# An RWKV-6 layer with an FP4 feed-forward on one core: half-width attention levels, row-wide rounding, no fillers, down products in three one-pass terms

## The chip, the cores and the metric

The kernel runs on one core of one Trainium2 chip. The core has a matrix engine (TensorE, PE in the profile), a vector engine (VectorE, DVE), a scalar engine (ScalarE, ACT), GpSimd (POOL) and SyncE (SP), which here only starts transfers. Each engine works through its own queue of instructions in order and waits on semaphores that other engines raise. The metric is the time of one execution in microseconds, measured on the device.

## What is computed

A layer adds two branches to its input of 4 sequences of 1024 tokens with 256 channels. Both start from the same layer norm. Cut to what matters here:

```python
def attn(x):                               # RWKV-6, 4 heads of 64 channels
    dxa = shifted_by_one_token(x) - x
    lora_h = tanh((x + dxa * miu_x) @ A_lora)
    w_in, k_in, v_in, r_in, g_in = x + dxa * (lambda_ + lora_h @ B_lora)
    k, v, r, g = k_in @ Wk.T, v_in @ Wv.T, r_in @ Wr.T, silu(g_in @ Wg.T)
    decay = exp(-exp(td_miu + tanh(w_in @ td_A) @ td_B))
    # per head and token t, S is 64 x 64:
    #   y_t = r_t @ (S + u * k_t^T v_t);   S = decay_t[:, None] * S + k_t^T v_t
    return (group_norm(y) * gamma + beta) * g @ Wo.T

def fp4(x):                                # blocks of 16 along the last dimension
    scale = max(max(|block|) / 6, 1e-12)
    return nearest_of(0, .5, 1, 1.5, 2, 3, 4, 6)(|x| / scale) * sign(x) * scale

def ffn(x):                                # inner width 704
    h = silu(fp4(x) @ fp4(w_gate).T) * (fp4(x) @ fp4(w_up).T)
    return fp4(h) @ fp4(w_down).T

out = x + attn(layernorm(x)) + ffn(layernorm(x))
```

All data is float32.

## The kernel before

The 1024 tokens are cut into eight chunks of 128. Step s treats chunk s of all four sequences at once. Its code has two parts on every engine: `front(s)` (token shift, the five projections, and what is left of chunk s-1) and `levels(s)` (the attention inside the chunk, and the first half of the feed-forward of chunk s). Steps 2 to 6 run in a hardware loop; steps 0, 1 and 7 are written out, and `finish` does what is left of chunk 7. Each engine's order is written out by hand in these functions.

*Attention inside a chunk.* The decays between two tokens are products, so the 128 x 128 matrix of one head is built in seven levels with block sizes m = 1, 2, 4, ... 64. `level(n)` on TensorE multiplies, in pairs of blocks, the keys of the even block with the queries of the odd one into one of the two PSUM tiles `pair`; in between `rescale_queries` (VectorE) and `rescale_keys` (GpSimd) multiply one side by the decay of a block, so that level n+1 waits for both. Each matmul has 64 moving columns (the odd blocks of 128 tokens). `keep_level` (VectorE, a copy under a mask, for m up to 8) and `keep_block` (ScalarE, from 16 on) put the blocks into `att`. `recurrence` then multiplies queries by the state and `att` by the values.

*Feed-forward.* A chunk has four rows (one for each sequence) of two units, 8 units of 352 inner channels: row b is units 2b and 2b+1. `gate_up(u)` (TensorE) fills the only PSUM tile `gu` with twelve one-pass matmuls of 352 columns, where each operand has been split into a high part with fewer bits and the low rest (three products: high by high, high by low, low by high). `silu` (ScalarE) and `ffn_product` (VectorE) empty it, and the next `gate_up` waits for that product. `ffn_scale` and `ffn_round` (VectorE) round one unit: a reduce, a reciprocal, a normalise, then two instructions that need `hidden_abs` from ScalarE in between. `scale_hidden` (GpSimd) multiplies by the block's scale into `hx`. When both units of a row are there, `hidden_transposes(b)` (TensorE) turns the row into PSUM tile `ft`, `hidden(b)` (ScalarE) copies it to SBUF as `hxt`, and `down(b)` multiplies it by `wdn` in six float32 matmuls, two records each in the trace. `add_down` (VectorE) adds the result. Row 0's transposes close the levels; rows 1, 2 and 3 are treated in the front of the next step, row 3's transposes and down in its levels. The third row of the text is row 2.

*Fillers.* `keep_busy(step, 3)` issues three matmuls into an unused PSUM region behind levels 2, 3 and 4.

*The order around the change.* In the front VectorE goes through statistics of y, product and rounding of units 4 and 5 around the streams (`stream`: mixes of W, K, V, R, G), then `head_norm` and the decay tree; TensorE goes through recurrence, down 0, gate_up 4, transposes 1, down 1, gate_up 5, the key projection, transposes 2, `y_transposes`, down 2, gate_up 6, and the value, output, R and G projections with gate_up 7 between. GpSimd adds x to each stream (`add_x`) and normalises y (`y_centre`, `y_scale`) between its row scalings. In step 0 the two groups of transposed down weights are copied to `wdn` by ScalarE (`weight_copy`).

```python
            def down(step, b):
                pe.wait_ge(s_hxt, before(step, 4) + b + 1)
                for t in range(KT):
                    w = P if t < KT - 1 else REST
                    mm = pe.matmul(dn, hxt[0:w, t, :], wdn[0:w, t, :], start=(t == 0), stop=(t == KT - 1))
```

## Time and profile before

| | us |
|---|---|
| median of three runs (759.39 to 760.49) | 760.27 |
| span of the profiled execution, first to last instruction | 756.8 |
| TensorE busy | 661.7 (87%) |
| VectorE busy | 632.4 (84%) |
| GpSimd busy | 335.2 (44%) |
| ScalarE busy | 291.1 (38%) |
| down products, TensorE (L375, 384 records) | 96.1 |
| matmuls of the levels up to m = 32 (L412, 2880 records) | 69.1 |
| fillers (L358, 63 records) | 20.3 |
| mean granted TensorE clock | 0.978 |

The median is the time of whole executions; the span leaves out what lies before the first and behind the last instruction, 3.5 us. Busy sums overlap, since the engines work side by side. A matmul's duration in the trace holds its way through the array, so where TensorE works in a row its price is the distance from one start to the next. A clock of 1.00 is 2.4 GHz, 0.50 is 1.2 GHz.

### The profile page before, as it was taken

The numbers are of one execution on the slowest core, as the hardware profiler recorded it, in microseconds if no ns is written. First come the engines' busy times: TensorE is split into PE (matmuls) and PEld (weight loads), VectorE is DVE, ScalarE is ACT, GpSimd is POOL, SyncE is SP. The second block draws the span as 40 slices with busy tenths as digits, with TensorE's granted clock in tenths as the row PEclk, the third lists the DMA queues.
The fourth block names the chain that finished last, engine by engine and source line by source line (L and its number), as shares of the span: only waits on it lengthen the run. The fifth ranks groups of instructions, "written<-read, shape, count | busy, mean of one in ns | idle before, by whom it ended". The sixth has DMA issues, their size and how long they took to land.

```text
span 756.8 us, 17222 instructions
## 1 busy us (share of the span) xinstructions
PE 661.7 (87%) x6873; PEld 481.5 (64%) x6873; DVE 632.4 (84%) x1093; ACT 291.1 (38%) x508; POOL 335.2 (44%) x245
## 2 busy tenths in 40 slices
PE   0386669999999999999999999999999999999986
PEld 0143558567767677567766587567766587576765
DVE  1799887799888898799888898889888898889773
ACT  1133045432635326442535235342535226343312
POOL 2356354533453355533553354632554344722540
PEclk9979799999999999999999999999999999999999
DMA  6100000000000000010000100000000100000000
GB/s 196 64 0 29 2 1 3 1 28 3 30 1 1 29 3 29 0 29 3 29 1 1 29 3 29 1 29 2 30 0 1 29 3 30 1 0 2 31 1 28
DMA packets 14081, 13.77 MB, mean 18 GB/s; under 512 B 1920, under 2 KB 13760, under 8 KB 14016
## 3 DMA queue, kind: packets, MB, share of 16 engines
q1 hardware_dynamic: 14016, 12.79, 5.3%
q8 instruction: 54, 0.88, 0.5%
q14 instruction: 11, 0.09, 0.0%
HBM read 8.60 MB, written 4.19 MB: 17 GB/s over the span
## 4 chain that ended last, share of the span: by engine, by line
DVE 32%; issue 24%; PE 17%; POOL 17%; ACT 6%; SPq 2%; DMA 1%; POOLq 0%; DVEq 0%; ACTq 0%
POOL xx L1293 5%; POOL kk L1320 4%; PE pair L336 3%; PE ft L375 3%; DVE xx L993 3%; DVE dt L1045 2%; DVE att L1079 2%; DVE att L1081 2%; DVE hv L909 2%; POOL xv L1274 2%; DVE hv L1009 2%; PE pair L459 2%; DVE hsc L1017 2%; DVE rr L1060 1%; PE pair L462 1%
## 5 line engine op out<-in xcount | busy, mean ns | idle before, releaser
L1293 POOL TENSOR_TENSOR xx<-xx,xnt 128x1024 f32<-128x1024 f32 x32 | 71.7, 2239 | 83.8 <-DVE xx L993 83.8
L1302 POOL TENSOR_TENSOR raw<-hv,hsc 128x352 f32<-128x352 f32 x64 | 50.8, 793 | 111.9 <-DVE hv L911 111.9
L375 PE MATMUL ft<-wdn,raw 128*128 128x256 f32 (+1 forms) x384 | 96.1, 392 | 3.5 <-ACT raw L732 3.5
L350 PE MATMUL gu<-wgu_hi,xqt_hi 128*128 128x352 f32 x256 | 89.6, 350 | 10.2 <-DVE hv L1009 10.2
L1320 POOL TENSOR_TENSOR kk<-kk,dt 128x512 f32<-128x512 f32 x48 | 58.6, 1221 | 87.5 <-PE pair L412 76.6
L336 PE MATMUL pair<-xx,wproj 128*128 128x512 f32 x192 | 91.3, 621 | 6.0 <-POOL xx L1293 6.0
L711 ACT ACTIVATE sg<-gu 128x352 f32<-128x352 f32 x64 | 29.7, 464 | 146.1 <-PE gu L350 146.0
L412 PE MATMUL pair<-rr,kk 64*64 64x64 f32 (+1 forms) x2880 | 69.1, 228 | 18.7 <-DVE bon L1214 9.9
L375 PEld LDWEIGHTS ft<-wdn,raw 128*128 128x128 f32 (+1 forms) x384 | 68.3, 189 | 25.6 <-issue 14.0
L350 PE MATMUL gu<-wgu_hi,xqt_lo 128*128 128x352 f32 x256 | 82.6, 323 | 0.0
L350 PE MATMUL gu<-wgu_lo,xqt_hi 128*128 128x352 f32 x256 | 82.5, 322 | 0.0
L412 PEld LDWEIGHTS pair<-rr,kk 64*64 64x64 f32 (+1 forms) x2880 | 59.4, 139 | 31.5 <-issue 15.7
L336 PEld LDWEIGHTS pair<-xx,wproj 128*128 128x128 f32 x192 | 36.0, 197 | 60.8 <-issue 60.8
L993 DVE SCALAR_TENSOR_TENSOR xx<-pair,vec,dxt 128x512 f32<-128x512 f32 x80 | 55.4, 743 | 19.9 <-PE pair L325 19.9
L350 PEld LDWEIGHTS gu<-wgu_hi,xqt_hi 128*128 128x128 f32 x256 | 48.0, 188 | 28.1 <-DVE hv L1009 19.6
L719 ACT ACTIVATE hmg<-hv 128x352 bf16<-128x352 f32 x64 | 31.7, 496 | 60.5 <-DVE hv L905 60.4
L909 DVE SCALAR_TENSOR_TENSOR hv<-hmg,hv 128x352 f32<-128x352 bf16 x64 | 48.4, 757 | 7.7 <-ACT hmg L719 7.5
L911 DVE SCALAR_TENSOR_TENSOR hv<-hmg,hv 128x352 f32<-128x352 bf16 x64 | 49.3, 770 | 2.2
L350 PEld LDWEIGHTS gu<-wgu_lo,xqt_hi 128*128 128x128 f32 x256 | 48.2, 188 | 0.2
L350 PEld LDWEIGHTS gu<-wgu_hi,xqt_lo 128*128 128x128 f32 x256 | 48.1, 188 | 0.0
L905 DVE SCALAR_TENSOR_TENSOR hv<-hv,hsc 128x352 f32<-128x352 f32 x64 | 45.1, 705 | 2.2
L1060 DVE TENSOR_TENSOR rr<-rr,dt 128x512 f32<-128x512 f32 x48 | 42.4, 883 | 4.2 <-PE pair L402 3.9
(146 smaller groups left out, 1341.4 us busy)
## 6 DMA issues: line engine op xcount, KB each, us to landing
xl<-in_x SPq DMA_DIRECT2D x8, 512.0 KB, 3.8
out<-raw SPq DMA_DIRECT2D x8, 512.0 KB, 2.8
raw<-in_w_gu SPq DMA_DIRECT2D x1, 1408.0 KB, 9.5
wproj<-in_w_proj SPq DMA_DIRECT2D x1, 1280.0 KB, 6.4
raw<-in_w_dn SPq DMA_DIRECT2D x1, 704.0 KB, 10.1
wblora<-in_b_lora SPq DMA_DIRECT2D x10, 32.0 KB, 1.8
walora<-in_w_lora SPq DMA_DIRECT2D x1, 160.0 KB, 3.0
wtdb<-in_td_b SPq DMA_DIRECT2D x2, 64.0 KB, 2.2
```

The source lines that it names most:

```text
L336: mm = pe.matmul(to[:, h * N:(h + 1) * N], wproj[:, w, k, h * P:(h + 1) * P], xx[:, f, k, :], start=(k == 0), stop=(k == HALVES - 1))
L350: mm = pe.matmul(gu[:, part * 512:part * 512 + HI], xs[:, k, b * L:(b + 1) * L], ws[:, k, c0:c0 + HI], start=(n == 0), stop=(n == len(term ...
L375: mm = pe.matmul(dn, hxt[0:w, t, :], wdn[0:w, t, :], start=(t == 0), stop=(t == KT - 1))
L412: mm = pe.matmul(to[keys, c0:c0 + HS].rearrange("p (n m) -> p n m", m=m), kk[rows, hb, keys], odd, start=True, stop=True)
L905: return v.scalar_tensor_tensor(to, blocks, factor, bcast(over, BLOCK), ALU.mult, ALU.mult)
L909: v.scalar_tensor_tensor(blocks, binade, FLAT, blocks, ALU.max, ALU.add).then_inc(dve_own, dve_did.one())
L911: return v.scalar_tensor_tensor(blocks, binade, FLAT, blocks, ALU.max, ALU.subtract, reverse1=True)
L993: ins = v.scalar_tensor_tensor(xx[:, f, h, :], src[:, h * N:(h + 1) * N], lam, dxt[:, h, :], ALU.add, ALU.mult)
L1060: v.tensor_tensor(r, r, bcast(over, m), ALU.mult).then_inc(s_rup, 1)
L1293: pool.tensor_tensor(x3, x3, xnt0, ALU.add).then_inc(s_xx, 1)
L1302: pool.tensor_tensor(blocked(to), hidden_blocks(u), bcast(hsc[:, u % 2, 0, :], BLOCK), ALU.mult).then_inc(s_hx, 1)
L1320: pool.tensor_tensor(k, k, bcast(over, m), ALU.mult).then_inc(s_kup, 1)
```

## The change

Four things, in one edit.

1. The levels treat the two halves of 64 tokens apart: matmuls have 32 moving columns, every level has 32 of them (64 records), and the masks and masked copies are half as wide. The blocks inside a half go to `near`; `keep_far` on ScalarE gathers, for the second half, its own keys and those of the first half in `far`, and `vlow` is a copy of the values with zeros for the second half.
2. Scale and round run once a row (704 channels) behind the products of both units, and so do `hidden_abs` and `scale_hidden`.
3. `keep_busy` and its calls are gone.
4. The down product uses one-pass matmuls on high and low parts, 18 for 6. The low parts of the row come from VectorE (`hidden_low`), for which `down` now waits, and the low parts of the weights from VectorE in step 0 (`weight_low_down`), for which TensorE waits there.

The core of the diff:

```diff
@@ TensorE
-            def keep_busy(step, n):
-                pe.wait_ge(s_hxt, before(step, 4))
-                for _ in range(n):
-                    pe.matmul(ft[:, 0:N], wgu_hi[:, 0, 0:P], xqt_hi[:, 0, :], start=True, stop=True)
             def hidden_transposes(step, b):
-                pe.wait_ge(s_hx, before(step, 8) + 2 * b + 2)
+                pe.wait_ge(s_hx, before(step, 4) + b + 1)
...
             def down(step, b):
-                pe.wait_ge(s_hxt, before(step, 4) + b + 1)
-                for t in range(KT):
+                pe.wait_ge(s_hlo, before(step, 4) + b + 1)
+                terms = [(hxt_hi, ws, t) for t in range(KT) for ws in (wdn_hi, wdn_lo)] + [(hxt_lo, wdn_hi, t) for t in range(KT)]
+                for n, (hs, ws, t) in enumerate(terms):
                     w = P if t < KT - 1 else REST
-                    mm = pe.matmul(dn, hxt[0:w, t, :], wdn[0:w, t, :], start=(t == 0), stop=(t == KT - 1))
+                    mm = pe.matmul(dn, hs[0:w, t, :], ws[0:w, t, :], start=(n == 0), stop=(n == len(terms) - 1))
...
                 for hb in range(HBS):
-                    for keys in ((slice(0, HS), slice(HS, L)) if hb else (slice(0, L),)):
+                    for half in (slice(0, HS), slice(HS, L)):
                         for q in range(2):
                             rows = slice(q * HS, q * HS + HS)
-                            odd = rr[rows, hb].rearrange("p (n two m) -> p n two m", two=2, m=m)[:, :, 1, :]
+                            odd = rr[rows, hb, half].rearrange("p (n two m) -> p n two m", two=2, m=m)[:, :, 1, :]
...
                         for t in (slice(0, HS), slice(HS, L)):
-                            mm = pe.matmul(to[t, q * HS:(q + 1) * HS], att[:, q * HBS + hb, t], vv[:, n, q], start=False, stop=(q == 1))
+                            keys, values = (far, vv) if t.start else (near, vlow)
+                            mm = pe.matmul(to[t, q * HS:(q + 1) * HS], keys[:, q * HBS + hb, :], values[:, n, q], start=False, stop=(q == 1))
@@ ScalarE
+            def keep_far(step):
+                act.wait_ge(s_keep, before(step, KEPT) + 2)
+                act.copy(far[HS:P], near[HS:P]).then_inc(act_own, act_did.one())
+                act.wait_ge(s_lev, through(step, 7))
...
+                act.copy(vlow[0:HS], pair[0][0:HS].rearrange("p (n q j) -> p n q j", q=2, j=HS)).then_inc(act_own, act_did.one())
                 act.copy(vv[:], pair[0][:].rearrange("p (n q j) -> p n q j", q=2, j=HS)).then_inc(s_v, 1)
@@ VectorE
+            def hidden_low(step, b):
+                v.wait_ge(s_hxt, before(step, 4) + b + 1)
...
+                v.tensor_tensor(hxt_lo[:, 0:KT - 1, :], ft[:, 0:(KT - 1) * P].rearrange("p (t n) -> p t n", n=P),
+                                hxt_hi[:, 0:KT - 1, :].bitcast(F32), ALU.subtract).then_inc(dve_own, dve_did.one())
+                v.tensor_tensor(hxt_lo[0:REST, KT - 1, :], ft[0:REST, (KT - 1) * P:KT * P], hxt_hi[0:REST, KT - 1, :].bitcast(F32),
+                                ALU.subtract).then_inc(s_hlo, 1)
...
-            def ffn_scale(step, u):
-                v.wait_ge(s_hm, before(step, 8) + u + 1)
+            def ffn_scale(step, b):
+                v.wait_ge(s_hm, before(step, 8) + 2 * b + 2)
...
             def finish(step):
+                hidden_low(step, 0)
                 y_bonus(step)
                 add_down(step, 0)
                 y_stats(step)
-                ffn_unit(step, 4)
+                ffn_product(step, 4)
+                hidden_low(step, 1)
                 add_down(step, 1)
-                ffn_unit(step, 5)
-                ffn_unit(step, 6)
-                ffn_unit(step, 7)
+                ffn_product(step, 5)
+                ffn_scale(step, 2)
+                ffn_round(step, 2)
+                ffn_row(step, 3)
+                hidden_low(step, 2)
                 gated(step)
                 add_down(step, 2)
+                hidden_low(step, 3)
                 add_attention(step)
                 add_down(step, 3)
```

Two places show how the order moves. The first is VectorE in the front, from the W and K streams to head_norm (`xx` is a stream, `fo<-ft` a down sum, `hv<-gu,sg` a product, `hv<-hmg,hv` the two instructions of a round). Before:

```order
L993 SCALAR_TENSOR_TENSOR xx<-pair,vec,dxt 128x512 x4
L1038 TENSOR_TENSOR fo<-ft,fo 128x256
L1009 TENSOR_TENSOR hv<-gu,sg 128x22x16
L1017 TENSOR_REDUCE hsc<-hv 128x22
L1019 RECIPROCAL hsc<-hsc 128x22
L905 SCALAR_TENSOR_TENSOR hv<-hv,hsc 128x22x16
L993 SCALAR_TENSOR_TENSOR xx<-pair,vec,dxt 128x512 x2
L909 SCALAR_TENSOR_TENSOR hv<-hmg,hv 128x22x16
L911 SCALAR_TENSOR_TENSOR hv<-hmg,hv 128x22x16
L896 TENSOR_REDUCE xsc<-xn 128x64
```

And after, on to the low parts of row 2:

```order
L1034 TENSOR_TENSOR hv<-gu,sg 128x22x16
L1041 TENSOR_REDUCE hsc<-hv 128x44
L1043 RECIPROCAL hsc<-hsc 128x44
L906 SCALAR_TENSOR_TENSOR hv<-hv,hsc 128x44x16
L1020 SCALAR_TENSOR_TENSOR xx<-pair,vec,dxt 128x512 x2
L910 SCALAR_TENSOR_TENSOR hv<-hmg,hv 128x44x16
L912 SCALAR_TENSOR_TENSOR hv<-hmg,hv 128x44x16
L897 TENSOR_REDUCE xsc<-xn 128x64
L899 TENSOR_SCALAR xsc<-xsc 128x64
L901 RECIPROCAL xsc<-xsc 128x64
L906 SCALAR_TENSOR_TENSOR xv<-xn,xsc 128x1024
L978 TENSOR_TENSOR hxt_lo<-ft,hxt_hi 128x640
```

The rounding of unit 4, which stood ahead of the streams, has moved into the instructions of unit 5, and the row's low parts stand behind head_norm.

The second place is ScalarE in the levels (`sg<-gu` is a silu, `hmg<-hv` the absolute value for a round). Before:

```order
L711 ACTIVATE sg<-gu 128x352
L719 ACTIVATE hmg<-hv 128x352
L711 ACTIVATE sg<-gu 128x352 x2
L719 ACTIVATE hmg<-hv 128x352
L684 COPY att<-pair 16x16x16 x4
```

And after:

```order
L718 ACTIVATE sg<-gu 128x352 x2
L726 ACTIVATE hmg<-hv 128x704
L718 ACTIVATE sg<-gu 128x352
L679 COPY near<-pair 16x16x16 x4
L718 ACTIVATE sg<-gu 128x352
L679 COPY near<-pair 32x16x32 x2
L687 COPY far<-near 64x1024
```

The absolute value now covers row 0 and stands between the second silu and the third; before, the first unit's stood between the first silu and the second.

## Rows read from the trace of the kernel before

**Rows 1.** Windows of one step and the finish: busy us of each engine, granted clock
```profile
200.28:286.15 85.87, 81.16 (x862) 59.28 (x862) 75.02 (x132) 36.35 (x65) 38.92 (x28) 1.00 0.04 13
...
715.41:756.80 41.39, 30.80 (x234) 25.61 (x234) 25.57 (x62) 9.37 (x20) 11.72 (x9) 0.98 0.04 15
```

**Rows 2.** Windows of the step's two stretches, front and levels, columns as above
```profile
200.28:257.00 56.72, 55.09 (x355) 37.50 (x356) 49.03 (x89) 26.71 (x46) 25.81 (x16) 1.00 0.04 12
257.00:286.15 29.15, 26.07 (x510) 21.78 (x508) 25.99 (x44) 9.64 (x20) 13.11 (x12) 1.00 0.05 17
```

**Rows 3.** Timeline of TensorE in the levels: start us, us, instruction, idle before
```profile
265.27 1.41 PE L412 MATMUL pair<-rr,kk 64*128 64x64 f32 x60
266.62 0.96 PE L358 MATMUL ft<-xqt_hi,wgu_hi 128*128 128x512 f32 x3
267.45 0.43 PE L350 MATMUL gu<-wgu_hi,xqt_hi 128*128 128x352 f32 x1
...
269.60 1.41 PE L412 MATMUL pair<-rr,kk 64*128 64x64 f32 x60
...
280.40 3.05 PE L375 MATMUL ft<-wdn,raw 128*128 128x256 f32 x12
283.29 0.33 PE L395 MATMUL pair<-rr,kk 64*128 64x64 f32 x2
```

**Rows 4.** Timeline of all engines around the third row's transposes and down, front
```profile
223.42 0.52 DVE L1009 TENSOR_TENSOR hv<-gu,sg 128x352 f32<-128x352 f32 x1
223.57 2.17 POOL L1293 TENSOR_TENSOR xx<-xx,xnt 128x1024 f32<-128x1024 f32 x1
...
226.05 1.40 DVE L993 SCALAR_TENSOR_TENSOR xx<-pair,vec,dxt 128x512 f32<-128x512 f32 x2
...
228.91 0.79 POOL L1302 TENSOR_TENSOR raw<-hv,hsc 128x352 f32<-128x352 f32 x1 [1.02 <-DVE hv L911]
...
229.75 0.87 PE L368 MATMUL ft<-consts,raw 128*128 128x128 f32 x6 [0.19 <-POOL raw L1302]
...
232.50 1.23 DVE L905 SCALAR_TENSOR_TENSOR xv<-xn,xsc 128x1024 f32<-128x1024 f32 x1
232.55 2.95 PE L375 MATMUL ft<-wdn,raw 128*128 128x256 f32 x12
```

**Rows 5.** Groups by line and shape: count, then busy us and mean ns
```profile
L1311 POOL TENSOR_TENSOR raw<-raw,wsc 128x704 f32<-128x704 f32 x6 | 9.2, 1529 | 0.5
...
L923 DVE SCALAR_TENSOR_TENSOR hv<-hv,ktok 128x704 f32<-128x704 f32 x3 | 2.7, 893 | 0.1
...
L953 DVE TENSOR_TENSOR wgu_lo<-gu,wgu_hi 128x768 fp32r<-128x768 f32 x1 | 1.0, 957 | 0.1
```

**Rows 6.** Timeline of all engines in the levels, masked copies to fourth gate_up
```profile
264.58 2.46 DVE L1079 COPY_PREDICATED att<-masks_sb,pair 128x1024 f32<-128x1024 uint32 x1
...
268.42 0.53 DVE L905 SCALAR_TENSOR_TENSOR hv<-hv,hsc 128x352 f32<-128x352 f32 x1
...
272.56 2.36 POOL L1382 TENSOR_TENSOR raw<-vv,bon 128x1024 f32<-128x1024 f32 x1
...
273.97 1.33 DVE L905 SCALAR_TENSOR_TENSOR hv<-hv,hsc 128x352 f32<-128x352 f32 x1
...
275.22 1.26 DVE L1079 COPY_PREDICATED att<-masks_sb,pair 128x1024 f32<-128x1024 uint32 x1
...
276.94 0.43 PE L350 MATMUL gu<-wgu_hi,xqt_hi 128*128 128x352 f32 x1 [0.28 <-DVE hv L1009]
```

**Rows 7.** Timeline of all engines in the finish
```profile
731.64 0.52 DVE L1009 TENSOR_TENSOR hv<-gu,sg 128x352 f32<-128x352 f32 x1 [0.22 <-ACT sg L711]
...
742.38 3.05 PE L375 MATMUL ft<-wdn,raw 128*128 128x256 f32 x12 [2.56 <-ACT raw L732]
```

**Rows 8.** Timeline of TensorE in step 0, second group of down weights
```profile
110.82 0.63 PE L426 MATMUL ft<-consts,raw 128*128 128x128 f32 x4 [1.47 <-ACT wdn L698]
```

**Rows 9.** Window in the front of step 0, columns as in rows 1
```profile
62.00:65.50 3.50, 3.25 (x9) 2.24 (x10) 3.42 (x5) 1.71 (x2) 3.50 (x3) 0.51 0.00 0
```

More of the change, by code:

```diff
@@ L164, in build @@
         bon = sb("bon", [P, B, H])
-        att = sb("att", [P, UNITS, L])
+        near = sb("near", [P, UNITS, HS])
+        far = sb("far", [P, UNITS, HS])
+        vlow = sb("vlow", [P, HBS, 2, HS])
         ktok = sb("ktok", [P, HALVES * B, P])
@@ L853, in levels @@
                 silu(step, 0)
+                silu(step, 1)
                 hidden_abs(step, 0)
-                silu(step, 1)
                 silu(step, 2)
-                hidden_abs(step, 1)
                 keep_block(step, 4)
@@ L860, in levels @@
                 keep_block(step, 5)
-                keep_block(step, 6)
+                keep_far(step)
                 if not tail:
@@ L1002, in ffn_product @@
                 v.wait_ge(s_sg, before(step, 8) + u + 1)
-                if u >= 4:
-                    v.wait_ge(s_hx, before(step, 8) + u - 3)
-                elif later(step):
-                    v.wait_ge(s_hx, before(step, 8) + u - 3)
+                if u >= 4 or later(step):
+                    v.wait_ge(s_hx, before(step, 4) + u // 2 - 1)
                 else:
@@ L1122, in front @@
                 if tail:
+                    hidden_low(prev, 0)
                     y_bonus(prev)
@@ L1156, in front @@
                 if tail:
+                    hidden_low(prev, 2)
                     decay_tree(step)
```

219 lines of the change are left out of this document (111 added, 108 removed).

## The prediction

> **What bounds the kernel now.** I read the windows by step first [rows 1]. From one recurrence to the next a step takes 85.87 us; eight chunks make seven such periods, so almost everything is a price per step, paid seven times, plus step 0 and the finish (41.39). TensorE is busy 81.16 of the 85.87 us, VectorE 75.02. Split in two, the step shows two different limits [rows 2]: in the front TensorE is busy 55.09 of 56.72 us, so a wait that is added there lengthens the step at once; in the levels it is busy 26.07 of 29.15 with fillers in it, and what paces it is the loop gate_up, silu (ScalarE), product (VectorE), next gate_up through one PSUM tile. The fourth gate_up still waits 0.28 for that product right behind its fillers [rows 6]. Third, VectorE and GpSimd hold each other up where both read SBUF twice: the normalise at 273.97 takes 1.33 us and ends only after GpSimd's 272.56 to 274.92, although the same form runs in 0.53 at 268.42 [rows 6]. So I follow who waits for whom in the two stretches, not busy sums.
>
> **Fillers.** Three groups go; one costs 266.62 to 267.45, 0.83 us [rows 3], 2.5 us per step of TensorE time. None of it is on the path as it stands: the gate_up behind waits for a product anyway. I count 0, with an upper bound of 2.5 if VectorE comes that much earlier.
>
> **Down products.** Before, 280.40 to 283.29: 2.89 us [rows 3]. After, 18 one-pass matmuls of 256 columns. The nearest row is gate_up's 12 one-pass matmuls of 352 columns, 267.45 to 269.60, 0.179 us each with both ends; 96 columns less at 2.4 GHz are 0.04 us less, so 18 x 0.139 = 2.5. The 64-row last tile is now visited twice instead of once. Estimate 2.6, between 2.3 (the row scaled by columns, 0.130 each) and 2.9 (no gain): 0.3 us each.
>
> **Half-width levels on TensorE.** Sixty records take 265.27 to 266.62, 1.35 us, 22 ns each with 64 moving columns [rows 3]. After, 64 records with 32 columns. If columns set the pitch, 0.7 us; if the record does, 1.4. These rows don't tell which. I take 1.4, the end nearest to what stands there, and keep 0.65 us on four levels (2.6 us per step) as the bound below. The Trainium skill, TensorE: Matmul & The Clock Gate, section "Wait — 56ns, not 53.3ns?", says that matmuls never start closer than about 25 ns however few columns they have. The 22 ns here are close to it; by that rule the level costs 1.4, by columns alone 0.7.
>
> **VectorE.** The masked copies halve: 2.46 us for the blocks of one and two, 1.26 for those of four and eight [rows 6], so about 3.3 us per step go. Row rounding joins two 352-wide instructions into one 704-wide: 0.89 us [rows 5] for 2 x 0.53 [rows 6], five times a row, about 0.8 us a row. New is hidden_low, four times a step: 768 elements from PSUM in two instructions; 768 in one take 0.957 [rows 5], so about 1.05. Sum: 3.3 + 3.2 - 4.2, some 2.3 us less work. The sum is not the effect: the joined instructions start later and the low parts stand in the path of the down products.
>
> **Front, the term that decides.** The unit to follow is the third row (units 4 and 5). Before, product 5 starts at 223.42, GpSimd scales the last 352 elements at 228.91, behind the round and the transposes start at 229.75, 0.19 us behind GpSimd; the down product follows at 232.55 without a wait [rows 4]. After, half of that row was not rounded earlier, so the whole row stands here. On the clock of before: the two downs ahead save 0.6, product 5 starts at 222.8 and ends 223.4; the reduce and the reciprocal (0.9 and 0.45, from one unit's in proportion) end at 224.8; the normalise waits for GpSimd's key addition, 2.17 us from 223.57 before and so done at 225.1 now, and runs 0.75 from there, 225.9; the value stream (1.40 in two) 227.2; the first round instruction waits out GpSimd's y scaling, which begins behind the normalise and takes some 1.8, 227.7, and ends 228.5; the second 229.4. GpSimd's scaling of 704 elements takes 1.53 [rows 5] instead of 0.79: 231.0. The transposes start 1.3 us later than before, and TensorE, done with the key projection by 228.9, waits 2 us. Then head_norm, which took VectorE from behind the round to 233.73 [rows 4], starts at 229.3; its scale instruction waits for the row scaling, its normalise for the value addition (until 233.2), and it ends at 234.2. Queued behind it stands hidden_low of this row: 235.25. Only then may the down start, 235.3 instead of 232.55: +2.75, less 0.3 for its length. ScalarE's exponentials and the decay tree are 1.2 later and are not last. From there TensorE has work back to back and gives back the one gap of 0.4 us that the gate projection had: **+2.0 us**.
>
> **Levels.** VectorE saves 1.1 us on each of the first two masked copies, but hidden_low of the fourth row stands between them and must wait for transposes and ScalarE's copy: the first product comes 0.3 us earlier. The second loop then gains more and loses it at GpSimd's bonus product: the normalise (now 704 wide) waits for it as before, and ScalarE has the third silu queued behind the rounding's absolute value of that row (order above). So the third product, which the fourth gate_up at 276.94 waits for [rows 6], comes between 0.5 us earlier and 0.5 later, and TensorE stands idle 3 us where the fillers were. I take **+0.2 us**, range -1.5 (VectorE gets in ahead of GpSimd) to +0.8.
>
> The vlow and far copies add 1.0 us each on ScalarE ahead of vv and behind the last blocks; their readers come 4 and 2 us later, so 0; if that cover goes, 1 us each.
>
> **Step 0 and finish.** In step 0 the two groups of down weights get low parts: TensorE waited 1.47 for ScalarE [rows 8] and now also waits for VectorE, 1.2 us for 1024 elements (957 ns for 768 [rows 5]) and 0.8 for the rest: +2. In the finish nothing covers the chain. Product 5 starts at 731.64, the third down at 742.38 [rows 7]. After: the second down waits for hidden_low behind the statistics, product 5 1.8 us later; row 2 takes 5.4 us to the end of its rounding, gate_up, silu and product of unit 7 3.7, row 3 another 4.9, hidden_low 1.05: the third down at 748.5, **+6 us**.
>
> **Sum.** The profiled execution has a span of 756.8; the median of the runs is 3.5 more. 7 x 2.2 + 2 + 6 = 23.4: span 780, time **784 us**. With -0.5 to +4 per step the ends are 765 and 796.
>
> **Rivals.** *TensorE's own time is the bound*: if the third row's low part lands before 232.5 on the clock of before, the front keeps 0.9 us of three shorter downs, and if the third product comes 2.5 us earlier the fillers' time is gained too. For it: 75.02 of 85.87 us on VectorE leave 11 us that could hide the longer row. Against it: 55.09 of 56.72 in the front are TensorE's already, so a late operand can't be made up. 7 x -3.4 + 8 = -16: 744 us, **faster**. Any mixture needs more than 1.1 us gain per step to pay step 0 and the finish.
> *The clock falls without fillers.* From 62.0 to 65.5 TensorE ran at a granted 0.51, the lower level of 1.2 GHz, after it had stood idle and done transposes [rows 9]; the levels' 3 us of idleness, and the front's waits with transposes between, resemble it. Half of 3.5 us lost per step is 1.7: 796 us. Against it: a wait of 2.56 us in the finish [rows 7] left that stretch at 0.98 in the mean [rows 1]. The Trainium skill, same page, section "Why this matters for your kernels", advises against idle gaps between bursts of matmuls because they bring the half clock back; no row here shows this kernel without fillers in a full step.
> *Waits and gains cancel* at -1.1 per step: 760 us.
>
> **Chances.** Forecast 0.55, clock 0.21, TensorE's time 0.20, cancelled 0.04. The range 752 to 802 leaves out the lower half of the third case and the top of the second. Faster by over 0.2% 0.20, within 0.2% 0.04, slower 0.76; 0.2% is about what a measurement of this kernel can tell from no change.
>
> **What would show it.** Right: a period of 88 us, a wait of the third row's transposes for GpSimd and of its down for VectorE, both from 0, a finish of 47 us, some 3 us of idleness before the fourth gate_up. Wrong: a down of the third row that starts without a wait; level groups of 0.7 us; a period under 84.8. A granted clock under 1.00 in the loop shows the second rival. The weakest step is the order in which VectorE and GpSimd get hold of SBUF.

## The result, and the profile after

The changed kernel takes 806.43 us (median of four runs, 803.8 to 808.5) against 759.83 beside it: a ratio of 1.0605, with a 95% interval of 1.0579 to 1.0632. The direction was as forecast; the loss is 46.6 us where 24 was forecast, and 806 lies outside the range of 752 to 802.

The windows of the changed kernel's steps, columns as in [rows 1] (the two figures behind the engines are the granted clock and the DMA share):

```profile
207.22:296.25 89.03, 79.61 (x900) 59.85 (x901) 69.96 (x120) 37.41 (x63) 39.85 (x24) 0.96 0.04 13
296.25:389.03 92.78, 83.79 (x900) 63.79 (x901) 68.89 (x120) 37.40 (x63) 40.39 (x24) 0.91 0.04 13
...
661.20:749.98 88.78, 78.31 (x900) 58.96 (x901) 67.04 (x109) 36.72 (x61) 38.64 (x22) 0.98 0.02 8
749.98:806.20 56.22, 41.17 (x258) 35.71 (x258) 25.28 (x56) 8.84 (x17) 10.84 (x6) 0.75 0.03 11
```

Where a period took 85.87 us at a clock of 1.00 ([rows 1]; the first of the seven 87.29 at 0.98), periods now take 88.78 to 92.78, at a clock of 0.91 to 0.98, and the finish 56.22 for 41.39. The first recurrence starts at 117.61 instead of 112.98. So of the 49.4 us by which the span grew, 4.6 are in step 0, 29.9 in the seven periods (749.98 - 117.61 against 602.43) and 14.8 in the finish. The medians grew by 46.6 only, since the profiled executions lie at different places among their runs: a whole execution is some 1.8 us longer than its own span (807.99 against 806.2 here), so of the 3.5 us between span and median before, about half is a difference between executions.

The same period in two stretches, front and levels (columns as in [rows 2]), and in the third line a piece of its levels:

```profile
207.22:267.14 59.92, 56.72 (x374) 39.34 (x374) 46.55 (x81) 27.49 (x44) 25.37 (x14) 0.97 0.03 11
267.14:296.25 29.11, 22.89 (x527) 20.52 (x527) 23.41 (x39) 9.91 (x20) 14.48 (x11) 0.94 0.05 17
286.50:290.00 3.50, 3.50 (x42) 3.12 (x43) 3.40 (x11) 0.66 (x2) 1.38 (x1) 0.51 0.00 0
```

Measured from the recurrence to the first level the front takes 59.92 us, for 57.03 before (the windows of [rows 2] split 0.3 us ahead of that level, which began at 257.31); the levels take 29.11 for 28.84, and some 3.4 us of them run at the lower level of the clock, 1.2 GHz. What precedes that piece stands in the timeline of all engines (start us, us, instruction, idle before and its releaser):

```profile
281.87 2.24 DVE L906 SCALAR_TENSOR_TENSOR hv<-hv,hsc 128x704 f32<-128x704 f32 x1
281.94 1.13 PE L417 MATMUL pair<-rr,kk 64*64 64x32 f32 x64
...
284.15 0.79 ACT L726 ACTIVATE hmg<-hv 128x704 bf16<-128x704 f32 x1 [4.94 <-DVE hv L906]
284.85 0.45 ACT L718 ACTIVATE sg<-gu 128x352 f32<-128x352 f32 x1
...
285.32 0.53 DVE L1034 TENSOR_TENSOR hv<-gu,sg 128x352 f32<-128x352 f32 x1 [0.59 <-ACT sg L718]
...
285.90 0.43 PE L360 MATMUL gu<-wgu_hi,xqt_hi 128*128 128x352 f32 x1 [2.83 <-DVE hv L1034]
...
288.50 0.50 PE L360 MATMUL gu<-wgu_lo,xqt_hi 128*128 128x352 f32 x1
```

Row 0's normalise ends at 284.11, the absolute value follows on ScalarE, the third silu is queued behind it, the product follows, and the fourth gate_up has waited 2.83 us. Behind that wait a gate_up matmul takes 0.50 us instead of 0.32. In the front TensorE has its longest wait at the third row's transposes. Its down product, which the low clock made late by itself, comes 0.2 us behind the low parts (timeline of all engines):

```profile
238.30 1.17 PE L372 MATMUL ft<-consts,raw 128*128 128x128 f32 x6 [1.96 <-POOL raw L1328]
...
242.11 0.27 DVE L980 TENSOR_TENSOR hxt_lo<-ft,hxt_hi 64x128 fp32r<-64x128 f32 x1
242.60 0.36 PE L380 MATMUL ft<-wdn_hi,hxt_hi 128*128 128x256 f32 x1
```

The three longest waits of TensorE in the finish; the last, at the third down, answers to the 2.56 us of [rows 7]:

```profile
762.69 0.39 PE L380 MATMUL ft<-wdn_hi,hxt_hi 128*128 128x256 f32 x1 [2.24 <-DVE hxt_lo L980]
...
776.86 0.42 PE L360 MATMUL gu<-wgu_hi,xqt_hi 128*128 128x352 f32 x1 [1.82 <-DVE hv L1034]
...
786.85 0.58 PE L380 MATMUL ft<-wdn_hi,hxt_hi 128*128 128x256 f32 x1 [4.66 <-DVE hxt_lo L980]
```

### The profile page after: what moved, and what is told of

The parts are those of the page before. It is cut to its first block, busy times and chain, and to the rows that moved or that the text cites. A ratio compares the mean times of both kernels' runs of the same rounds, so it can differ in the third digit from the quotient of the medians.

```text
span 806.2 us, 17619 instructions
## 1 busy us (share of the span) xinstructions
PE 670.1 (83%) x7194; PEld 504.2 (63%) x7194; DVE 591.4 (73%) x1000; ACT 299.8 (37%) x492; POOL 343.1 (43%) x214
## 4 chain that ended last, share of the span: by engine, by line
PE 39%; DVE 26%; issue 20%; POOL 8%; ACT 4%; SPq 2%; DMA 1%; DVEq 0%; POOLq 0%; ACTq 0%
PE ft L380 9%; PE gu L360 8%; DVE xx L1020 4%; POOL xx L1322 3%; PE pair L346 3%; PE pair L417 3%; PE pair L498 3%; PE ft L372 2%; DVE hsc L1041 2%; PE pair L465 2%; DVE hv L910 2%; PE pair L469 2%; POOL xv L1303 2%; POOL kk L1346 2%; PE pair L335 2%
## 5 line engine op out<-in xcount | busy, mean ns | idle before, releaser
L1346 POOL TENSOR_TENSOR kk<-kk,dt 128x512 f32<-128x512 f32 x48 | 74.0, 1543 | 94.6 <-PE pair L417 81.9
L718 ACT ACTIVATE sg<-gu 128x352 f32<-128x352 f32 x64 | 29.5, 461 | 151.3 <-PE gu L360 151.3
L1328 POOL TENSOR_TENSOR raw<-hv,hsc 128x704 f32<-128x704 f32 x32 | 44.4, 1386 | 87.5 <-DVE hv L912 87.5
L417 PE MATMUL pair<-rr,kk 64*64 64x32 f32 x3072 | 60.1, 231 | 19.9 <-DVE bon L1242 12.3
L417 PEld LDWEIGHTS pair<-rr,kk 64*64 64x64 f32 x3072 | 54.9, 147 | 30.4 <-issue 18.0
L346 PEld LDWEIGHTS pair<-xx,wproj 128*128 128x128 f32 x192 | 36.1, 198 | 59.8 <-issue 59.8
L380 PE MATMUL ft<-wdn_hi,hxt_hi 128*128 128x256 f32 x192 | 60.2, 340 | 12.5 <-DVE hxt_lo L980 12.5
L380 PEld LDWEIGHTS ft<-wdn_hi,hxt_hi 128*128 128x128 f32 x192 | 38.3, 199 | 21.2 <-DVE hxt_lo L980 15.3
L1034 DVE TENSOR_TENSOR hv<-gu,sg 128x352 f32<-128x352 f32 x64 | 33.5, 523 | 24.5 <-ACT sg L718 23.1
L380 PE MATMUL ft<-wdn_lo,hxt_hi 128*128 128x256 f32 x192 | 50.9, 292 | 0.0
L726 ACT ACTIVATE hmg<-hv 128x704 bf16<-128x704 f32 x32 | 25.2, 788 | 59.9 <-DVE hv L906 59.9
L738 ACT CAST hxt_hi<-ft 128x640 fp32r<-128x640 f32 x32 | 22.1, 691 | 66.6 <-PE ft L372 66.5
```

What stands on the lines that cost most here:

```text
L346: mm = pe.matmul(to[:, h * N:(h + 1) * N], wproj[:, w, k, h * P:(h + 1) * P], xx[:, f, k, :], start=(k == 0), stop=(k == HALVES - 1))
L380: mm = pe.matmul(dn, hs[0:w, t, :], ws[0:w, t, :], start=(n == 0), stop=(n == len(terms) - 1))
L417: mm = pe.matmul(to[half, c0:c0 + HS // 2].rearrange("p (n m) -> p n m", m=m), kk[rows, hb, half], odd, start=True, stop=True)
L718: act.activation(sg[:, u % 2, :], gu[:, 0:HI], ACT.Silu).then_inc(s_sg, 1)
L726: act.activation(blocked(hmg[:]), row_blocks(b), ACT.Abs, scale=HALF_STEP).then_inc(s_habs, 1)
L1034: v.tensor_tensor(hidden_blocks(u), blocked(gu[:, 512:512 + HI]), blocked(sg[:, u % 2, :]), ALU.mult).then_inc(s_hm, 1)
```

## The experiments

The theory after the result: the waits are those of the forecast, and they lower TensorE's clock, which then stretches what follows. The rivals: the fillers alone held the clock; or the three-term products are the cost by themselves. Medians and ratios to the kernel before, measured beside each (759.8 to 762.8 us); "periods" are those of the profiled execution, without the first and the last:

| run | median us | ratio, 95% interval | periods us | clock in them |
|---|---|---|---|---|
| before | 759.83 | | 85.86 to 85.90 | 1.00 |
| changed | 806.43 | 1.0605 [1.0579, 1.0632] | 89.0 to 92.8 | 0.91 to 0.98 |
| e1_no_fill | 761.67 | 0.9999 [0.9975, 1.0024] | 85.84 to 86.01 | 1.00 |
| e2_after_fill | 796.03 | 1.0447 [1.0396, 1.0498] | 88.35 to 89.86 | 0.98 to 1.00 |
| e3_after_f32down | 791.95 | 1.0413 [1.0369, 1.0457] | 87.35 to 93.39 | 0.91 to 0.98 |
| e4_after_units | 830.53 | 1.0912 [1.0871, 1.0953] | 93.74 to 95.58 | 0.93 to 0.95 |
| e5_half | 753.65 | 0.9913 [0.9879, 0.9947] | 83.93 to 85.62 | 0.98 to 1.00 |
| e6_rows | 792.79 | 1.0416 [1.0372, 1.0460] | 88.09 to 91.27 | 0.96 to 1.00 |
| e7_three | 846.75 | 1.1128 [1.1082, 1.1173] | 95.01 to 99.55 | 0.91 to 0.96 |
| e8_one_visit | 792.65 | 1.0405 [1.0340, 1.0471] | 87.51 to 91.08 | 0.93 to 0.98 |
| e9_half_bonus | 745.97 | 0.9809 [0.9770, 0.9848] | 83.89 | 1.00 |
| e10_after_gaps | 791.10 | 1.0390 [1.0348, 1.0431] | 88.23 to 89.54 | 0.98 to 1.00 |
| e11_half_nofill | 754.35 | 0.9906 [0.9875, 0.9938] | 85.41 to 85.44 | 0.98 |
| e12_half_bonus_fin | 744.22 | 0.9774 [0.9734, 0.9813] | 83.88 to 83.90 | 1.00 |
| e13_half_bonus_only | 747.51 | 0.9813 [0.9774, 0.9852] | 83.86 to 85.37 | 0.98 to 1.00 |
| e14_rescued | 786.85 | 1.0324 [1.0299, 1.0349] | 88.74 to 89.10 | 0.96 |
| e15_fin_low | 803.44 | 1.0525 [1.0487, 1.0562] | 89.05 to 91.46 | 0.94 to 0.98 |
| e16_product_first | 802.63 | 1.0531 [1.0503, 1.0560] | 89.71 to 91.37 | 0.95 to 0.96 |

### Fillers: taken from the kernel before, put back into the changed one

```diff
# e1_no_fill, against before; e2_after_fill puts the same lines back into the changed kernel (waiting there for the low parts)
                 level(step, 2)
-                if tail:
-                    keep_busy(step, 3)
# and so behind levels 3 and 4
```

> The kernel before with the three groups of fillers taken out and nothing else changed. Theory (the clock falls because the fillers are gone): the granted clock in the seven periods drops below 0.98 with stretches of 3.4 us at the lower level, and the time rises by about 1.5 us a period, 768 to 780 us. Rival (the clock fell in the changed kernel because of its long waits, or because it does less on TensorE everywhere): the gaps of the fillers here are only about 1 us each, the clock in the loop stays at 1.00 and the time at 760 us, within 3.

> The changed kernel with the fillers put back where they stood (three matmuls behind levels 2, 3 and 4). Theory (fillers hold the clock): the loop is back at 0.99 to 1.00, the periods come to 87 to 88 us from 88.8 to 92.8, and the time to 775 to 788 us. Rival (waits and less work on TensorE, not the fillers, bring the clock down): periods and clock stay as in the changed kernel, 800 to 812 us, since the fourth gate_up still waits about 2 us behind its fillers.

Without fillers the kernel before loses nothing; a window of its second period:

```profile
203.51:289.36 85.85, 78.61 (x853) 57.84 (x853) 75.01 (x132) 36.37 (x65) 38.91 (x28) 1.00 0.04 13
```

TensorE is busy 2.5 us less, 78.61 for 81.16 [rows 1], and the clock stays at 1.00: the theory of e1 fell, its rival held, here with waits of 0.7 to 1.4 us. The fillers are worth nothing there, as the prediction had counted, and their absence alone doesn't lower the clock. In the changed kernel they fill part of longer waits, and 10 us come back, fewer than the theory's 18 or more and more than the rival's 6 or less. That run has a period that is free of low stretches, and shows the waits alone; the whole, front and levels, and the third row's chain in the front:

```profile
208.70:297.05 88.35, 79.26 (x909) 59.34 (x910) 70.16 (x120) 37.43 (x63) 39.04 (x24) 1.00 0.04 13
208.70:268.51 59.81, 55.42 (x375) 38.46 (x375) 46.66 (x81) 27.51 (x44) 25.38 (x14) 1.00 0.03 10
268.51:297.05 28.54, 23.85 (x536) 20.88 (x536) 23.50 (x39) 9.92 (x20) 13.66 (x11) 1.00 0.06 21
```

```profile
231.68 0.52 DVE L1046 TENSOR_TENSOR hv<-gu,sg 128x352 f32<-128x352 f32 x1
...
238.36 1.39 POOL L1340 TENSOR_TENSOR raw<-hv,hsc 128x704 f32<-128x704 f32 x1 [1.83 <-DVE hv L924]
...
239.80 0.88 PE L378 MATMUL ft<-consts,raw 128*128 128x128 f32 x6 [1.97 <-POOL raw L1340]
...
243.62 0.27 DVE L992 TENSOR_TENSOR hxt_lo<-ft,hxt_hi 64x128 fp32r<-64x128 f32 x1
243.94 0.38 PE L386 MATMUL ft<-wdn_hi,hxt_hi 128*128 128x256 f32 x1 [1.18 <-DVE hxt_lo L992]
```

At full clock a period costs 88.35, 2.5 us more than before: the front 2.8 more, the levels 0.3 less. The fourth gate_up still waits 1.36 behind its fillers. The forecast was 2.2, of it 2.0 and 0.2.

### One part taken back, one part alone

```diff
# e3_after_f32down, against the changed kernel: down and hidden as before, hidden_low and weight_low_down gone
-                pe.wait_ge(s_hlo, before(step, 4) + b + 1)
+                pe.wait_ge(s_hxt, before(step, 4) + b + 1)
# e4_after_units: ffn_scale, ffn_round, hidden_abs, scale_hidden by units, in before's places
-                    ffn_scale(prev, 2)
+                    ffn_scale(prev, 4)     # ahead of the state's update; ffn_scale(prev, 5) here
# e5_half, e6_rows, e7_three: that part of the change alone, on the kernel before with its fillers
```

> The changed kernel with the down products in float32 again, so without the low parts of the row and of the weights; half-width levels, row-wide rounding and no fillers stay. Theory (the wait of the down products for the low parts is the smaller share, the clock the larger): the wait of 1.2 us before the third down goes, step 0 gives back 4 us and the finish 3, the clock stays below 0.97: 788 to 798 us. Rival (the three-term down is the main cost): 762 to 775 us.

> The changed kernel with scale and round by units of 352 channels again; half-width levels, three-term down products and no fillers stay. Theory (the row-wide rounding makes the long waits, of the third row's transposes for GpSimd and of the fourth gate_up for its product, and these bring the clock down too): both waits fall under 1 us, the clock in the loop rises to 0.98 or more, 770 to 785 us. Rival (fillers alone hold the clock): the clock stays at 0.95, and only the wait itself is saved, 2 us a period: 790 to 797 us.

> The kernel before with the half-width levels alone; fillers, rounding by units and float32 down products stay. Theory (they relieve VectorE by 3.3 us and TensorE by 1.2 us a period, and ScalarE's new copies are covered): periods of 84.5 to 85.5 us against 85.87, clock 1.00, 750 to 758 us. Rival (the levels are paced by GpSimd's rescaling and the new copies of near into far delay the recurrence): 86.5 to 88 us a period, 765 to 775 us.

> The kernel before with scale and round by rows of 704 channels alone; fillers, full-width levels and float32 down products stay. Theory (the third row's transposes wait 2 us for GpSimd, and the third silu queues behind the row's absolute value): the front grows by 1.6 us, the fourth gate_up waits 1 to 2 us, periods of 87.5 to 89 us, 772 to 784 us, more if the clock falls too. Rival (fewer instructions on VectorE pay for the later start): 756 to 763 us.

> The kernel before with the three-term down products alone; fillers, full-width levels and rounding by units stay. Theory (VectorE's low parts stand behind the rounding of units and each of the three downs in the front waits for them, 0.7, 2.2 and 2.0 us, while the product itself is no shorter: 2.90 against 2.88 us): periods of 91 to 94 us, step 0 and finish 10 us more, 805 to 835 us. Rival (the low parts cost something only where rows make them late): 87 us a period, 770 to 780 us.

Three of the five came out otherwise than the theory's number, and they say more than the two that fitted, e3 and e5. e3 fits by its total and not by its parts: without the low parts step 0 gives back 2.5 us, the periods 3.8 and the finish 9.9 (46.36 us at a clock of 0.93) where 3 were expected. It is still 30 us slower than the kernel before, so the three-term products aren't the whole cost. Half-width levels alone are a gain of 7 us, though their clock isn't the 1.00 of the theory. Rows alone cost 32 us, more than expected, since their waits lower the clock; the run's one period at full clock takes 88.09, 2.2 us over before. The three-term products alone are the worst of all, 86 us, and taking rows out of the changed kernel makes it 24 us slower, where both theories had it faster. One reason shows in the traces and the order of both: with rounding by units, row 0's low parts stand on VectorE behind the two roundings of row 1, row 1's behind that of unit 4, and all three downs of the front wait. TensorE's timeline of e7_three, one period:

```profile
315.24 0.39 PE L378 MATMUL ft<-wdn_hi,hxt_hi 128*128 128x256 f32 x1 [0.78 <-DVE hxt_lo L984]
...
328.75 0.43 PE L378 MATMUL ft<-wdn_hi,hxt_hi 128*128 128x256 f32 x1 [2.25 <-DVE hxt_lo L984]
...
348.55 0.38 PE L378 MATMUL ft<-wdn_hi,hxt_hi 128*128 128x256 f32 x1 [1.99 <-DVE hxt_lo L984]
```

In the changed kernel the first two of these don't wait at all (its downs at 212.16 and 222.84), and the third waits 1.18 behind the 1.97 of its transposes. So the row-wide rounding, a loss by itself, takes most of these waits away again; for row 1 by moving unit 4's rounding out of the queue ahead of its low parts. The times of the four parts don't add up. At full clock the levels alone do: half width gives 2.0 us a period (26.9, e9 below), rows cost 0.7 (29.5, e6) and the low parts 0.9 (29.7, e7), which makes 28.4 of 28.84, and e2 has 28.5. The fronts of e3 and e6, which have rows and no low parts, take 58.6 us at full clock, so that of the front's 2.8 the rows' own chain is 1.6 and the low parts are 1.2.

### The down product's order of terms

```diff
# e8_one_visit, against the changed kernel
-                terms = [(hxt_hi, ws, t) for t in range(KT) for ws in (wdn_hi, wdn_lo)] + [(hxt_lo, wdn_hi, t) for t in range(KT)]
+                terms = [(hs, ws, t) for t in range(KT) for hs, ws in ((hxt_hi, wdn_hi), (hxt_hi, wdn_lo), (hxt_lo, wdn_hi))]
```

> The changed kernel with the 18 terms of a down product in another order: all three of a tile together, so that the last tile of 64 rows is visited once and not twice; nothing else changes. Theory (the 0.2 us steps into and out of the 64-row tile are what keeps the product at 2.90 us): a down product of 2.5 to 2.65 us, 0.3 us saved in each of the four that TensorE doesn't wait for anyway, 1 us a period, 796 to 801 us. Rival (the price is in the weight loads of 18 separate matmuls, whatever their order): 2.9 us and 803 to 809 us.

TensorE at the end of a down product of the changed kernel, which began at 212.16 (`64*128` is the last tile; the second visit to it is the last of the six matmuls in the fourth line):

```profile
213.33 0.28 PE L380 MATMUL ft<-wdn_lo,hxt_hi 128*128 128x256 f32 x1
213.54 0.39 PE L380 MATMUL ft<-wdn_hi,hxt_hi 64*128 64x256 f32 x1
213.76 0.28 PE L380 MATMUL ft<-wdn_lo,hxt_hi 64*128 64x256 f32 x1
213.97 1.17 PE L380 MATMUL ft<-wdn_hi,hxt_lo 128*128 128x256 f32 x6
...
215.06 0.33 PE L481 MATMUL pair<-consts,kk 128*128 128x128 f32 x1
```

And in e8_one_visit, where it began at 299.76:

```profile
301.51 0.28 PE L380 MATMUL ft<-wdn_hi,hxt_lo 128*128 128x256 f32 x1
301.72 0.39 PE L380 MATMUL ft<-wdn_hi,hxt_hi 64*128 64x256 f32 x1
301.95 0.28 PE L380 MATMUL ft<-wdn_lo,hxt_hi 64*128 64x256 f32 x1
302.07 0.28 PE L380 MATMUL ft<-wdn_hi,hxt_lo 64*128 64x256 f32 x1
302.27 0.98 PE L481 MATMUL pair<-consts,kk 128*128 128x128 f32 x7
```

From one start to the next a 128-row matmul takes 0.117 us; the step into or out of the 64-row tile, and the one behind it, take 0.21 to 0.23 each. With one visit a product takes 2.51 us, with two 2.90, as long as the float32 product that it replaced (2.89 [rows 3]). The whole gained 14 us, more than expected: the periods fell by 11.4 us in sum, where 0.39 x 4 x 7 is 11, and the finish by 3.5, at a clock of 0.79 for 0.75. Fronts at a clock of 1.00 took 58.6 us for 59.8, three products of 0.39; for the rest the runs don't part the shorter product from the clock.

### Fillers where the waits are

```diff
# e9_half_bonus, on e5_half; e11_half_nofill is e5_half without fillers, e13_half_bonus_only has only these
+            def fill(to, n):
+                for _ in range(n):
+                    pe.matmul(to[:, 0:N], wgu_hi[:, 0, 0:P], wgu_hi[:, 1, 0:N], start=True, stop=True)
                 mm.then_inc(s_bonmm, 1)
+                if tail:
+                    fill(ft, 5)
                 level(step, 1)
# e12_half_bonus_fin: also fill(ft, 4), fill(ft, 6) and fill(gu, 9) ahead of gate_up 6, gate_up 7 and down 2 of the finish
# e10_after_gaps: the changed kernel with fill in five waits of a period and three of the finish
```

> The half-width levels alone, as in the run of them, and five more fillers in the wait of 1.67 us for the second level's queries (behind the bonus sums). Theory (each period's low stretch of 3.4 us, which began behind that wait, comes from the idleness there): clock 1.00 in the loop, periods of 83.9 us as in the one period that was free of it, 739 to 746 us. Rival (the clock falls for another reason): one low stretch a period as before, 752 to 757 us.

> The changed kernel with fillers laid into its waits: 11 before the fourth gate_up, 2 before the second, 5 behind the bonus sums, 8 before the third row's transposes, 5 before its down product, and 4, 7 and 17 in the finish. Their results are not used. Theory (the waits of 1.2 to 2.8 us are what lowers the clock; the rest of the loss is the waits themselves): clock 0.99 to 1.00 in the loop, periods of 88 to 88.5 us, a finish of 48 to 50 us, 780 to 788 us. Rival (the clock depends on the changed kernel's useful matmuls as a whole, or the waits hardly matter): clock 0.96 or less, or periods under 87 us; 798 us or more, or 772 or less.

> The half-width levels alone, with the fillers taken out. Theory (as in the kernel before, gaps of about 1 us between the level and the next gate_up don't lower the clock, only the longer wait before the second level does): one low stretch a period, 752 to 757 us as with fillers. Rival (with levels that are 0.3 us shorter the gaps grow to 1.5 us and the clock falls there too): 760 to 772 us.

> The half-width levels with the five fillers behind the bonus sums, and fillers in the waits of the finish too (4, 6 and 9). Theory (the finish loses 2 to 3 us to the lower clock): a finish of 41.5 us instead of 44.3, 737 to 743 us. Rival (the finish is a chain on VectorE and ScalarE that TensorE's clock doesn't lengthen, or fillers delay it): 0 to 2 us slower than without them.

> The half-width levels with five fillers behind the bonus sums and none behind the levels. Theory (the only wait that lowers the clock is the one behind the bonus sums; gaps of about 1 us behind the levels do nothing, and the old fillers cost a little where a level is short): clock 1.00, periods of 83.4 to 83.9 us, 741 to 746 us. Rival (with the shorter levels the gaps do lower the clock once the first wait is filled): 750 to 757 us.

This is the cleanest test of wait and clock. Windows of e5_half: a period with a low stretch, the piece with the stretch, and the one inner period that had none. TensorE waits 1.67 us ahead of the second level, from 257.7 to 259.4 in the first of them:

```profile
198.47:284.09 85.62, 80.77 (x886) 59.99 (x886) 71.82 (x132) 38.35 (x67) 39.41 (x28) 0.98 0.04 14
260.00:264.00 4.00, 4.00 (x58) 3.90 (x51) 2.35 (x3) 0.85 (x2) 1.72 (x1) 0.57 0.02 4
540.59:624.52 83.93, 79.07 (x885) 58.35 (x886) 71.87 (x132) 38.34 (x67) 39.37 (x28) 1.00 0.05 14
```

And a period of e9_half_bonus, with its front:

```profile
198.17:282.06 83.89, 80.41 (x890) 59.18 (x891) 71.88 (x132) 38.35 (x67) 39.45 (x28) 1.00 0.04 14
198.17:255.20 57.03, 55.39 (x356) 37.64 (x356) 49.14 (x89) 27.99 (x47) 26.02 (x17) 1.00 0.03 12
```

Five matmuls whose results nobody uses, laid into the 1.67 us, give every inner period its 1.00 and 83.89 us: one low stretch had cost 1.6 us. The fillers behind the levels don't replace them: with these (e5) and without (e11) a period is 85.4 to 85.6 at 0.98. e13, with the five alone, lies between theory and rival. Two of its five inner periods fell to 0.98, each behind a wait of 1.45 us that the old fillers had covered:

```profile
522.84 0.43 PE L352 MATMUL gu<-wgu_hi,xqt_hi 128*128 128x352 f32 x1 [1.45 <-DVE hv L1012]
```

So with half-width levels the old fillers still do something. The finish's fillers in e12 moved nothing that these runs tell: it takes 41.4 us in e9 and e12, for the 44.3 of e5 that they were to cure had gone in e9 without them. e9_half_bonus and e12_half_bonus_fin beat both kernels, by about 2% against before.

In the changed kernel the same cure, in its longer waits, brings a period and the finish to

```profile
208.51:296.77 88.26, 84.70 (x932) 63.18 (x932) 70.17 (x120) 37.45 (x63) 39.44 (x24) 1.00 0.04 13
739.79:792.10 52.31, 41.35 (x286) 35.10 (x286) 25.29 (x56) 8.74 (x17) 10.85 (x6) 0.89 0.04 12
```

The total falls by 15 of the 46.6 us, as the clock comes back; at full clock the waits stay, 2.4 us a period. Two low stretches are left in the periods, both at a wait of 1.11 us ahead of the recurrence. The finish was to be 48 to 50 us and is 52.3, with a wait of 2.24 us that was not filled and a low stretch behind it; the total missed its band by 3 us.

### The waits' own causes, moved one at a time

```diff
# e15_fin_low, finish on VectorE (ScalarE's hidden(2) ahead of hidden_abs(3) too)
-                ffn_row(step, 3)
+                ffn_product(step, 6)
+                ffn_product(step, 7)
                 hidden_low(step, 2)
+                ffn_scale(step, 3)
+                ffn_round(step, 3)
# e16_product_first, levels on VectorE (and silu(2) ahead of hidden_abs(0) on ScalarE)
-                ffn_scale(step, 0)
                 keep_level(step, 3)
                 ffn_product(step, 2)
+                ffn_scale(step, 0)
# e14_rescued: e8, e15 and e16 together, with fillers in three waits of a period and three of the finish
```

> The changed kernel with everything that the runs so far name put right: the third product and silu of the levels ahead of row 0's rounding, the low parts of row 2 ahead of row 3's rounding in the finish, the three terms of a tile together, and fillers behind the bonus sums, before the third row's transposes, before its down product and in the finish. Theory (what stays is the row's own chain on VectorE and GpSimd in the front, 2 us of wait, less 1 us of shorter down products): periods of 85 to 86.5 us, a finish of 46 to 48, 765 to 775 us, still slower than before. Rival (the shorter products and levels now pay): 755 us or less.

> The changed kernel with one thing moved in the finish: row 2's low parts (and ScalarE's copy of it) ahead of the rounding of row 3. Theory (the third down waits 4.66 us because its low parts stand behind that rounding): the wait falls to about 1 us, the finish from 56 to 51 to 53 us, 801 to 804 us. Rival (row 3 is then late by as much, and the clock sets the finish): 806 us, within 2.

> The changed kernel with one thing moved in the levels: the third silu on ScalarE ahead of row 0's absolute value, and the third product on VectorE ahead of row 0's reduce, reciprocal and normalise. Theory (the fourth gate_up waits 2.83 us for a product that is queued behind row 0's rounding, and that wait lowers the clock in most periods): the wait falls under 1 us, the levels shorten by 1.5 to 2 us, the low stretch there goes, 7 periods x 2.5 to 3.5: 780 to 790 us. Rival (the rounding then ends later, GpSimd's scaling of row 0 too, and the transposes that close the levels wait instead): 798 to 808 us.

The waits moved, they didn't go. In e15_fin_low the third down waits 0.99 instead of 4.66, and the fourth row's transposes now wait for GpSimd; in e16_product_first the fourth gate_up doesn't wait, and the last level waits for queries, whose rescaling is queued behind row 0's rounding, head_stats and the fourth product. The two timelines of TensorE:

```profile
784.39 0.39 PE L380 MATMUL ft<-wdn_hi,hxt_hi 128*128 128x256 f32 x1 [0.99 <-DVE hxt_lo L980]
791.66 0.69 PE L372 MATMUL ft<-consts,raw 128*128 128x128 f32 x2 [4.29 <-POOL raw L1331]
```

```profile
284.51 0.43 PE L360 MATMUL gu<-wgu_hi,xqt_hi 128*128 128x352 f32 x1
...
293.83 0.66 PE L400 MATMUL pair<-rr,kk 64*128 64x64 f32 x2 [2.46 <-DVE rr L1085]
```

e15 gave the 3 us that were expected, though its four runs (799.88 to 806.37) overlap those of the changed kernel; its finish fell to 52.35. e16 gave 4 instead of some 20: its rival held by the number and not by the reason, since the last level waits and the transposes that close the levels don't. e14_rescued, which was expected at 765 to 775, takes 786.85. Its finish is the 47.45 us that was expected, at a clock of 0.93; its windows show what its periods lost. The same wait for queries, some 2.8 us there in six of the seven periods and 1.57 in the last, is followed by a low stretch in each:

```profile
204.58:293.68 89.10, 82.83 (x919) 62.99 (x919) 68.87 (x120) 37.40 (x63) 38.76 (x24) 0.96 0.04 13
289.50:297.00 7.50, 6.51 (x87) 5.81 (x87) 4.78 (x8) 4.77 (x9) 2.18 (x3) 0.54 0.21 72
```

## Why the prediction was right in kind and wrong in size

**The front was right.** On the clock of before, e2's third row has its product at 223.3 (predicted 222.8), its transposes at 231.4 behind a wait of 1.97 for GpSimd (predicted 231, 2), the end of its low parts at 235.5 (235.25) and its down at 235.5 (235.3). The price of the front, 2.8 for 2.0, was off in three small terms: the down starts 0.2 later, the product is not 0.3 shorter, and the gate projection's gap gave back 0.2, not 0.4.

**The levels came out near by luck.** The fourth gate_up waits 2.83 us, "some 3", for a product behind ScalarE's absolute value, as forecast. A level costs neither 0.7 us nor 1.4: between the second level and the transposes behind it lie 1.06 us.

```profile
271.03 1.14 PE L417 MATMUL pair<-rr,kk 64*64 64x32 f32 x64 [1.67 <-DVE bon L1242]
272.09 0.87 PE L372 MATMUL ft<-consts,raw 128*128 128x128 f32 x6
```

By columns it would have been 0.7, by the pitch of the row 1.4. The trace shows why it is neither: between blocks of 64 x 64 the pitch is the same for 64 columns and for 32, but the row's 22 ns also held the slow steps around four records 128 wide, which are gone (last section). The floor of about 25 ns between starts that the Trainium skill states (TensorE: Matmul & The Clock Gate, "Wait — 56ns, not 53.3ns?") would make 64 records 1.6 us, an estimate, and not the 1.4 that the prediction wrote for it. The 16.6 ns of these records lie under that floor, and the measurement decides. With the masked copies the half width is worth 2.0 us a period once the clock stays up: e9's levels take 83.89 - 57.03 = 26.9 us for 28.84 before. The forecast saw 3.3 us on VectorE go and placed the gain at nothing, since the low parts and the rows' rounding stood in its place; in the changed kernel those two cost 1.7 of the 2.0, and 28.5 is left.

**The three-term product** was sized at 2.6 and measured 2.90: the second visit to the 64-row tile, which the text named, was priced at almost nothing and costs 0.39 (e8). Its other cost, low parts in VectorE's queue, was sized well for row 2. That the first two downs would wait as well without the rounding by rows, was not foreseen; e4 and e7 showed it.

**The clock is the step that failed.** It stood as a rival with a chance of 0.21 and a price of 1.7 us a period; it should have been a term of the sum. The rival's title put it down to the missing fillers, and that was wrong (e1). Its text also named the idleness ahead of the fourth gate_up and the front's waits, which the forecast itself had found, and these are what lowered the clock (e9, e10). In the changed kernel the wait of 2.83 us was followed by a low stretch in six of the seven periods, those of 1.96 and 1.67 in three each; in e1 waits of 1.38, 0.74, 1.21 and 1.17 us in a period were followed by none. The prediction argued against it with one wait of 2.56 us in the finish that had left the clock at 0.98 [rows 1, 7]. One case was no evidence: the same wait, in the same place, was followed by a low stretch in e5 and e11 (finish of 44.36 and 43.05 us) and not in e1, e9 and e13 (41.4). The rule of the Trainium skill that it cited (TensorE: Matmul & The Clock Gate, "Why this matters for your kernels"), idle gaps bring the half clock back, agrees with these runs in kind; the gaps that it warns of are longer than the waits of 1.45 to 2.83 us that were enough here.

The price was nearly right, in part by luck: 29.9 us in seven periods, less 7 x 2.4 of waits at full clock (e10), leave 13 us, 1.9 a period. But the seven periods hold 59.7 us at the lower level, 8.5 a period where one stretch of 3.5 was reckoned with, and lost about 0.2 us for each and not half; in e5 a stretch of 3.4 us did cost half, 1.6. In sum the span grew by 49.4 us where 23.4 were forecast: 13 of the other 26 are the clock in the periods, 1.4 their longer waits, 8.8 the finish and 2.6 step 0.

**The finish** was forecast at 47.4 and takes 56.2. Its waits are there in the forecast places. Nearly half the rest is the stretch up to the third down, 36.9 us for 27.0, forecast 33.1; the other half is what follows, 19.35 for 14.42, forecast unchanged, at a clock of 0.68:

```profile
749.98:786.85 36.87, 26.14 (x200) 23.35 (x201) 20.62 (x51) 8.00 (x15) 10.36 (x6) 0.79 0.01 3
786.85:806.20 19.35, 15.04 (x58) 12.36 (x58) 4.65 (x6) 0.85 (x2) 0.48 (x1) 0.68 0.08 28
```

How much of the 8.8 us is the clock and how much waits that it makes longer, the runs don't part: with fillers in three waits it stayed at 0.89 and 52.3 us. Without the low parts the finish takes 46.36 (e3), so these brought 9.9 of the 14.8 us, together with the low stretches behind their waits. **Step 0** lost 1.8 us to waits for the low weights, where 2 were forecast (2.46 and 1.56 us for 1.47 and 0.73). The other 2.8 go with a low stretch (0.51 from 98.5 on), but that it cost them isn't shown: step 0 differs as much between executions of the same code. In e1 it is that of before and ended 3 us later, in e15 that of the changed kernel and ended 1.5 us later.

**The rivals.** TensorE's own time as the bound, 744 us, fell as a forecast for this change. That half-width levels with five fillers come to the same figure (e9, e12) is chance: their down products are those of before. Cancellation fell. The second rival was the forecast plus the clock's price in the periods, 796; with the 8.8 us that the finish and the 2.6 that step 0 lost beyond the forecast it comes to 807; a granted clock under 1.00 in the loop was to be its sign, and is there. The range ended at 802 because it allowed nothing for those two.

## What to carry to other kernels

A wait that a change adds to a busy TensorE has two prices: itself, and the work behind it at half clock; put both into the sum for each wait of the size seen here (1.45 to 2.83 us), and try a handful of idle matmuls in that very wait before giving the change up. What fillers are worth depends on the wait that they stand in: in the kernel before, in gaps of 0.7 to 1.2 us, they could go for nothing. Undo and add each part of a bundle on its own: here one part of four was a gain of 1%, of 2% with five fillers, that the bundle hid, and another was a loss by itself that the bundle needed.

## What the runs showed of the hardware that was not expected

- Halving the columns of a level saved nothing a record. Single records in the traces show that a group of four blocks of 64 x 64 takes 58 ns, with 64 moving columns (before, from 265.75) as with 32 (changed, from 271.1). The level fell from 1.35 [rows 3] to 1.06 us because it no longer begins with four records of 64 x 128, around which steps of 153, 202 and 87 ns stood.
- The step into or out of a tile of 64 rows and the one behind it took 0.21 to 0.23 us instead of 0.117, so the order of the terms of one sum was worth 0.39 us of 2.90.
- A wait of 1.67 us, once a period, was followed by some 3.4 us at 1.2 GHz in five of seven periods (e5), and five unused matmuls in it were enough to prevent that (e9). Once the five stood there alone, waits of 1.45 us were followed by the same in two of seven (e13).
